# Four x buffers in the LayerNorm stage, and the chunk convolution moved out of the state update

### Which function is being tuned?

```python
def _layernorm(x, axis=-1, eps=1e-5):
    m = jnp.mean(x, axis=axis, keepdims=True)
    v = jnp.var(x, axis=axis, keepdims=True)
    return (x - m) / jnp.sqrt(v + eps)
...
zxbcdt = hidden_states @ in_proj_w.T
z = zxbcdt[..., :DIN]
xBC = zxbcdt[..., DIN:DIN + CONVD]
dt = zxbcdt[..., DIN + CONVD:]
xBC = _causal_conv1d(xBC, conv_w, conv_b)      # 4 taps per channel, then silu
...
dt = jax.nn.softplus(dt + dt_bias)
y = _ssd(x.reshape(b, l, NH, HDIM), Bm, Cm, dt, A, D)   # chunks of 256 tokens
y = _gated_rmsnorm(y, z, norm_w)
return y @ out_proj_w.T
...
def step(state, inp):                          # inside _ssd, chunk after chunk
    dec, cs = inp
    return (state * dec[..., None, None] + cs, state)
...
x = x + _L0_attn_ref(_layernorm(x, axis=-1), ...)
x = x + _L0_ffn_ref(_layernorm(x, axis=-1), ...)   # 16 experts and a shared one
```

### What was edited?

xf gets four buffers instead of two, with a semaphore for each (the third and fourth are dC and dC2, which the chunk loop uses later as well), and a load waits for the work on the tile four before. In the chunk loop, the load and the whole convolution of chunk c are emitted at the head of chunk c, for all chunks; the functions emit_ldchunk and emit_conv and their calls inside chunks 0 to 3 are gone.

```diff
@@ -148,7 +148,7 @@
 
     with contextlib.ExitStack() as c0:
         e0 = c0.enter_context
-        xf = [e0(nc.sbuf_tensor(f"xf{i}", [128, TOKT], F32)) for i in range(2)]
+        xf = [e0(nc.sbuf_tensor(f"xf{i}", [128, TOKT], F32)) for i in range(4)]
         sqb = e0(nc.sbuf_tensor("sqb", [128, TOKT], BF16))
         srow = e0(nc.sbuf_tensor("srow", [1, 3 * 512], F32))
         mB = e0(nc.sbuf_tensor("mB", [128, TOKT], BF16))
@@ -174,23 +174,25 @@
             cp_marks = []
             pe_marks = []
             for fc in range(KC):
-                sl = fc % 2
-
-                def ld_x(sync, fc=fc, sl=sl):
-                    if fc >= 2:
-                        sync.wait_ge(sS.h, sc_marks[fc - 2])
-                        sync.wait_ge(sV.h, cp_marks[fc - 2])
-                    dX[sl].inc(sync.dma_start(
+                sl = fc % 4
+
+                p0sem = [dX[0], dX[1], dC, dC2][sl]
+
+                def ld_x(sync, fc=fc, sl=sl, p0sem=p0sem):
+                    if fc >= 4:
+                        sync.wait_ge(sS.h, sc_marks[fc - 4])
+                        sync.wait_ge(sV.h, cp_marks[fc - 4])
+                    p0sem.inc(sync.dma_start(
                         out=xf[sl][:], in_=din["xin"][fc * 128:(fc + 1) * 128, :]), 16)
                 B.sync(ld_x)
 
-                def do_cp(vector, fc=fc, sl=sl):
-                    vector.wait_ge(dX[sl].h, dX[sl].n)
+                def do_cp(vector, fc=fc, sl=sl, p0sem=p0sem):
+                    vector.wait_ge(p0sem.h, p0sem.n)
                     cp_marks.append(sV.inc(vector.tensor_copy(xln[:, fc, :], xf[sl][:])))
                 B.vector(do_cp)
 
-                def do_sq(scalar, fc=fc, sl=sl):
-                    scalar.wait_ge(dX[sl].h, dX[sl].n)
+                def do_sq(scalar, fc=fc, sl=sl, p0sem=p0sem):
+                    scalar.wait_ge(p0sem.h, p0sem.n)
                     if fc >= 1:
                         scalar.wait_ge(sT.h, pe_marks[fc - 1])
                     sc_marks.append(sS.inc(scalar.activation(sqb[:], xf[sl][:], AF.Square)))
@@ -572,12 +574,14 @@
 
             cm = {}
             pending_rms = []
-            conv_done = set()
-
-            def emit_ldchunk(c):
+
+            for c in range(2 * NCH):
+                main = c >= NCH
+                prev_main = c - 1 >= NCH
                 tok0 = 3 + c * CHK
-
-                def ld_chunk(sync, c=c, tok0=tok0):
+                mc = c - NCH
+
+                def ld_chunk(sync, c=c, tok0=tok0, prev_main=prev_main):
                     if c == 0:
                         sync.wait_ge(sV.h, ST_INIT)
                     elif c >= 2:
@@ -592,14 +596,12 @@
                     dCp.inc(sync.dma_start(out=cdex[c % 2][:, :],
                                           in_=cdr_scr[c:c + 1, :].to_broadcast([128, NH])), 16)
                 B.sync(ld_chunk)
-                cm[("chld", c)] = (dC if c % 2 == 0 else dC2).n
-
-            def emit_conv(c, qlo, qhi):
-                prev_main = c - 1 >= NCH
-                for q in range(qlo, qhi):
-                    def conv_mm(tensor, c=c, q=q):
+                CH_LD = (dC if c % 2 == 0 else dC2).n
+
+                for q in range(17):
+                    def conv_mm(tensor, c=c, q=q, CH_LD=CH_LD):
                         if q == 0:
-                            tensor.wait_ge((dC if c % 2 == 0 else dC2).h, cm[("chld", c)])
+                            tensor.wait_ge((dC if c % 2 == 0 else dC2).h, CH_LD)
                             if c == 0:
                                 tensor.wait_ge(dG.h, WEXP)
                         if q >= 2:
@@ -631,20 +633,8 @@
                             pCv[:, (q % 2) * 512:(q % 2) * 512 + 512]
                             .rearrange("p (a b) -> p a b", a=2), AF.Silu))
                     B.scalar(conv_ev)
-                if qhi == 17:
-                    cm[("silu", c)] = cm[("cvev", c, 16)]
-                    cm[("cvmm", c, NCC - 1)] = cm[("cvmmq", c, 16)]
-
-            for c in range(2 * NCH):
-                main = c >= NCH
-                prev_main = c - 1 >= NCH
-                tok0 = 3 + c * CHK
-                mc = c - NCH
-
-                if c not in conv_done:
-                    emit_ldchunk(c)
-                    emit_conv(c, 0, 17)
-                    conv_done.add(c)
+                cm[("silu", c)] = cm[("cvev", c, 16)]
+                cm[("cvmm", c, NCC - 1)] = cm[("cvmmq", c, 16)]
 
                 if debug and c == NCH:
                     def dump_xconv(gpsimd, c=c):
@@ -719,9 +709,6 @@
                     vector.tensor_copy(C2[:, 0:256], xcv[:, 33, 0:256])
                     cm[("cb_ev", c)] = sV.inc(vector.tensor_copy(C2[:, 256:512], xcv[:, 33, 0:256]))
                 B.vector(cb_ev)
-
-                if c < NCH:
-                    emit_ldchunk(c + 1)
 
                 if pending_rms:
                     pending_rms.pop()()
@@ -888,13 +875,7 @@
                         cm[("supd_h", c, hg)] = sV.inc(vector.tensor_add(
                             state[:, hg * 512:(hg + 1) * 512], stu[:, :], pCS[:, :]))
                     B.vector(do_supd)
-
-                    if c < NCH:
-                        emit_conv(c + 1, 2 * hg, 2 * hg + 2)
                 cm[("supd", c)] = cm[("supd_h", c, 7)]
-                if c < NCH:
-                    emit_conv(c + 1, 16, 17)
-                    conv_done.add(c + 1)
 
                 def post_state(vector, c=c, main=main):
                     vector.wait_ge(sV.h, cm[("supd", c)])
```

### What does the profiler show before the change?

How to read it: one execution, slowest core, us unless ns; L and a number is a source line. 1 busy time by engine, 2 the same in 40 slices (tenths; PEclk the granted TensorE clock), 3 DMA queues, 4 the chain that set the end, 5 groups by cost and what they waited for, 6 DMA issues and landing times. The chain is left out here.

```text
span 5733.5 us, 43883 instructions; the slowest of 8 cores (5649.2 to 5733.5 us)
## 1 busy us (share of the span) xinstructions
PE 3664.3 (64%) x17045; PEld 1689.3 (29%) x17344; DVE 1463.6 (26%) x1996; ACT 760.0 (13%) x753; POOL 822.5 (14%) x589
## 2 busy tenths in 40 slices
PE   3399996353130221301188398989989899989984
PEld 0144443242020110100033143434444444434431
DVE  2411112144532424326011411211112111111112
ACT  3000001352020020200000020202020211111110
POOL 0000000122424424245200000000000000000000
PEclk7699998676565555655599699999999999999996
DMA  3673463434825526353641435354544444544443
GB/s 120 69 95 70 79 109 68 32 36 41 79 42 75 80 38 78 55 67 74 155 100 51 115 63 77 63 80 72 80 74 67 74 74 69 78 74 70 65 65 124
DMA packets 408138, 429.77 MB, mean 75 GB/s; under 512 B 38112, under 2 KB 380132, under 8 KB 405760
## 3 DMA queue, kind: packets, MB, share of 16 engines
q0 software_dynamic: 234896, 218.77, 26.7%
q1 hardware_dynamic: 173040, 208.19, 19.4%
HBM read 592.07 MB, written 53.61 MB: 113 GB/s over the span
## 5 line engine op out<-in xcount | busy, mean ns | idle before, releaser
L1585 PE MATMUL pdt<-hbuf,wgu 128*128 128x512 bf16 x3196 | 747.2, 395 | 188.3 <-DMA wgu<-dwt 115.0
L1486 PE MATMUL pg<-g_xln,wgu 128*128 128x512 bf16 x3196 | 751.3, 386 | 80.8 <-DMA wgu<-gut 67.6
L345 PE MATMUL pq<-xln,wblk 128*128 128x512 bf16 (+1 forms) x3199 | 703.9, 380 | 117.0 <-DMA wblk<-w1t 113.5
L1491 PE MATMUL pu<-g_xln,wgu 128*128 128x512 bf16 x3204 | 733.3, 379 | 3.2
L812 PE MATMUL pY<-Dsc,xdtT 128*64 128x256 bf16 x256 | 55.2, 406 | 885.8 <-POOL Csc L791 885.8
L1507 ACT ACT_TABLE_LOAD x204 | 261.7, 1283 | 1937.2 <-PE pu L1491 1937.2
L1585 PEld LDWEIGHTS pdt<-hbuf,wgu 128*128 128x128 bf16 x3264 | 327.9, 101 | 607.5 <-issue 251.7
L345 PEld LDWEIGHTS pq<-xln,wblk 128*128 128x128 bf16 (+1 forms) x3264 | 320.6, 98 | 500.4 <-issue 118.5
L1486 PEld LDWEIGHTS pg<-g_xln,wgu 128*128 128x128 bf16 x3264 | 323.1, 99 | 478.2 <-issue 105.7
L1518 DVE TENSOR_TENSOR tgu<-sgb,pu 128x512 bf16<-128x512 bf16 x204 | 140.2, 687 | 1216.1 <-ACT sgb L1507 1216.1
L1491 PEld LDWEIGHTS pu<-g_xln,wgu 128*128 128x128 bf16 x3264 | 319.4, 98 | 385.1
(11 more groups left out here) (160 smaller groups left out, 2475.1 us busy)
## 6 DMA issues: line engine op xcount, KB each, us to landing
wgu<-gut POOLq DMA_DIRECT2D x34, 2048.0 KB, 14.0
wgu<-dwt POOLq DMA_DIRECT2D x64, 768.0 KB, 11.7
wblk<-w1t POOLq DMA_DIRECT2D x16, 2048.0 KB, 23.4
eadB<-ead_scr SPq DMA_DIRECT2D x128, 256.0 KB, 9.9
eacB<-eac_scr SPq DMA_DIRECT2D x128, 256.0 KB, 9.5
wgu<-gut POOLq DMA_DIRECT2D x28, 768.0 KB, 10.9
xbc_c<-xbc_scr SPq DMA_DIRECT2D x8, 2210.0 KB, 24.3
xbc_scr<-stg SPq DMA_DIRECT2D x34, 513.0 KB, 9.4
```

Source lines behind the costliest of these rows:

```text
L345: mm = tensor.matmul(pq[pbase + ts][0:m, :], wblk[sl][:, kc, ot * 128:ot * 128 + m], xln[:, kc, toff + ts * 512:toff + (ts + 1) * 512], st ...
L1486: tensor.matmul(pg[:, ts * 512:(ts + 1) * 512], wgu[wsl][:, kc, jj * 256:jj * 256 + 128], g_xln2[:, kc, ts * 512:(ts + 1) * 512], start=(k ...
L1491: mm = tensor.matmul(pu[:, ts * 512:(ts + 1) * 512], wgu[wsl][:, kc, jj * 256 + 128:(jj + 1) * 256], g_xln2[:, kc, ts * 512:(ts + 1) * 512 ...
L1585: mm = tensor.matmul(pdx[:, ts * 512:(ts + 1) * 512], wgu[ei][:, half + kc, ot4 * 128:(ot4 + 1) * 128], hbuf[ei][:, kc, ts * 512:(ts + 1) ...
```

### What were the times without the change?

| what | value |
|---|---|
| times of the two runs | 5745.87 and 5957.42 us, median 5851.64 us |
| the profiled execution | 5735.84 us |
| its span, slowest core (core 4) | 5733.5 us |
| spans of the 8 cores | 5649.2 to 5733.5 us |
| mean granted TensorE clock, both dies | 0.809 and 0.808 of full speed |
| busy in the span: PE, DVE, ACT, POOL | 64%, 26%, 13%, 14% |
| LayerNorm stage | about 0 to 217 us |
| chunk loop: first convolution matmul to that of the last chunk | 1069.6 to 2390.3 us |

### What happened to the run time?

The kernel now needs 2.0% more time.

The changed kernel took 1.0195 times as long as the kernel before (95% interval 1.0148 to 1.0242). On the undisturbed 5746 us that is 112 us more (85 to 139 us).

What follows compares the result with a forecast made beforehand. LayerNorm was taken as bound by TensorE freeing sqb, not loads; the chunk loop by ScalarE's convolution, now behind GpSimd's update. 0 + 54 - 7 = +47 us on 5746 us gave 5793 us, range 5755 to 5860.

Steps and rivals of the forecast that it cites:

- the x tiles are held up by TensorE through the one buffer of squares: LayerNorm stage: ScalarE's square idles 3.62 us per tile for TensorE to free sqb; four x buffers bring about 0 us.
- each of chunks 1 to 3 gets 18 us longer: Chunk loop: GpSimd's update, about 21 us with waits, stands ahead of the convolution; 38.3 us becomes 56, +54 us in all.
- chunk 4 gets 7 us shorter: Chunk 4's convolution: its 25.80 us load wait vanishes behind some 18 us of remaining update and an earlier load, -7 us.
- Chunks 5 to 7 are not touched: Later chunks of the chunk loop: claimed unaffected by the change, so the sum holds no term for them.
- The rival way named for an outcome that is not slower: LayerNorm stage: if x loads, not PE, end ScalarE's waits, four buffers give back up to 54 us, at 5739 us.

### Why was the prediction wrong?

The forecast was 5793 us, 47 us slower. Measured were 112 us more, 1.0195 times (1.0148 to 1.0242), which is about 5858 us. The direction was right, the size less than half; that the time still lies just inside the range of 5755 to 5860 us is luck, as no term of the sum stands for what came.

The main cause of the outcome is twofold: taking the convolution out of the state update costs 60 us in the history chunks, and four scan stages whose code did not change grow from 197.0 to 207.7 us, 43 us in all, because the two cores of a pair (0 and 1, 2 and 3, and so on) now start them closer together (8.7 us apart, not 18.0 us) and slow each other's broadcast loads (one load of 256 KB lands after 5.0 us while the partner is out of its scans, and after 10.2 us while it is in them).

- Said: the x tiles are held up by TensorE through the one buffer of squares, not by their loads, so four buffers bring nothing. Right: ScalarE still waits 3.5 us per tile for TensorE, and with the four buffers alone the kernel took 1.0017 times as long (0.9987 to 1.0047).
- Said: each of chunks 1 to 3 gets 18 us longer, 54 us in all, as the state update no longer hides under the convolution. Right in mechanism and nearly in size: from the first step of an update to the transposes of the next chunk 38.3 us became 58.0 us, 59 us for the three. The update alone took 22.8 us where 21 were counted.
- Said: chunk 4 gets 7 us shorter, since its load is hidden. The load was hidden, but the size was taken from one core, the slowest, which had waited longest (25.80 us, against 17.73 us on another). On average over the cores the stretch that ends in chunk 4 went from 57.3 to 58.3 us, so the gain of 7 us was a loss of 1 us.
- Said: "Chunks 5 to 7 are not touched", and the sum has no term for the scans of the main chunks 4 to 7. This step failed, and it is the larger miss: the term put at nothing measured 43 us. The instructions of the main chunks are the same, but their time depends on when the partner core does the same. A step of the scans takes 4.88 us while the partner is outside its scans and 6.57 us while it is inside: alone, VectorE sets the pace, together, the loads that it waits for do. In the kernel before, the wait for the load of chunk 4 was longer for the core behind (25.23 against 17.73 us in one pair) and so pushed the pair apart. The change made the wait vanish for both. Across this wait the offset of a pair grew by 5.9 to 7.9 us in all 12 pairs of the three kernels that had it, and by 0.5 us at most in the 12 pairs of three kernels that did not. With only this load issued earlier in the kernel before, and the convolution left interleaved, the history stage (the four history chunks, up to the first scan) was 13 us shorter, but the scans rose from 200.5 to 212.9 us each and the whole loop got 38 us longer. With the load issued later in the changed kernel, the history stage was 31 us longer than in the kernel with the moved convolution alone, on the same chip, and the loop 12 us shorter. A wait that looked like pure loss, counted as 7 us to be gained, was worth some 40 to 50 us downstream.
- The rival way named for an outcome that is not slower, that the loads of x hold ScalarE up and four buffers give back up to 54 us, did not occur.

The sum of the chunk loop, 60 + 43 = 103 us, is within the interval of the measured 112 us (85 to 139 us); the remaining 9 us are not assigned.

The Trainium skill, page "HBM Reference", section "Specifications (TRN2)", says that the two cores of a pair share the bandwidth of one memory domain, and that both streaming get about 358 GB/s each. That pairs are the unit agrees with this trace: a step beside the partner's scans takes 6.82 us with none of the six other cores scanning and 6.85 us with all of them. The amounts do not come near such a share: two loads of 256 KB in a step of 4.57 us are 115 GB/s for a core alone, and in 6.6 us 79 GB/s for each of the two together. An estimate from that page's figure would so leave room for both, and the slowing of these loads is not explained by the amount alone.

Three things stay open. What the two cores contend for in these broadcast loads was not found. With 30 of the 32 loads of one of the two broadcast blocks left out of each main chunk, in the kernel before and in the changed one, the surcharge on a step (what it takes longer with the partner in its scans) fell only from 1.69 to 1.15 us, and the two kernels still lay 7.7 us apart per scan stage, where at most 3 us had been expected; so the slowing does not follow the amount loaded, and it is not ruled out that a part of the difference comes by another way. The offset alone does not account for all either: if a step took 4.57 us alone and 6.7 us together, a us of offset would save 6.7 / 4.57 - 1 = 0.47 us per scan stage, an estimate, while the measured slope is 0.69 us. By that estimate the mean offset over the four chunks, which fell from 29.0 to 16.5 us, gives 5.9 of the 10.7 us per stage; the steps taken together also get slower, 6.57 to 6.82 us, as the pair moves closer. And why the load of chunk 4 makes the core behind wait longer was not tried.

### What carries over to other kernels?

- On a chip whose cores run the same program, a stage that waits for transfers can have a price that depends on how far the partner core is from the same point (here 0.69 us less per us of offset). A change ahead of it that alters no instruction of it can make it faster or slower; compare the starting offsets of the pairs, not only the code.
- A wait that lasts longer for the core that comes later is a spacer. Before it is counted as gain, look at what the two cores do next, and take its size from the mean of all cores, not from the slowest one.
- Interleaving two chains with different engines (here ScalarE's Silu and GpSimd's update) was worth nearly the length of the shorter one: 20 us of 23 us here.

### What did the runs show of the hardware that had not been expected?

- Broadcast loads of 256 KB on two cores of a pair disturb each other at 79 GB/s per core: from issue to landing one took 5.0 us alone and 10.8 us together on core 3, and a step of 4.57 us became 5.8 to 9.3 us when the partner came in. The six other cores, doing the same, made no such difference (6.82 and 6.85 us per step).
- Leaving out nearly half of these loads left a lone core's step as it was (median 4.57 us) and the time of a load beside the partner's too (10.2 and 10.0 us); only the step with the partner fell, from 6.57 to 5.86 us.
- In a step of a core whose partner was not scanning (4.6 us) VectorE had no idle time, yet the same scan takes 2.01 us once and 0.66 us another time; the long ones lie where GpSimd multiplies (1398.61 to 1401.72 us in that step). What holds them there was not tried.
- The load of chunk 4 took far longer than its neighbours: on the slowest core of the kernel before it was issued at 1275.95 us and its convolution began at 1332.32 us, 56 us later, against a median of 24.3 us from issue to landing for the eight loads of its kind. The broadcast loads queued behind it are not the reason: with this load issued earlier, and nothing issued behind it for 35 to 55 us, it took 40 to 56 us to land on the eight cores, 47 us on average as before, and on three of them it landed before anything stood behind it. The cause stays open.
